# Own tokens turned to features in the gradient loop's last step, and the start of the second pass reordered

### Which function is being tuned?

```python
h = patches @ W.T + b                                   # own tokens
n = layernorm(h)
# one AdamW step on a two-layer memory, gradient over the tokens of all images
nWs, nbs = adamw_step(Ws, gWs), adamw_step(bs, gbs)
q = n @ Wq
a1 = q + silu(q @ nWs[0] + nbs[0])
h = h + a1 + silu(a1 @ nWs[1] + nbs[1])                 # tokens with what is recalled
x = layernorm(h)
u = rmsnorm(x, ln1_w)                                   # attention's input
q, k, v = heads(u @ wq.T), heads(u @ wk.T), heads(u @ wv.T)   # 4 query heads, 2 key heads, 16 wide
q, k = rope(q), rope(k)
y = softmax(causal(q @ k.T) / 4) @ v
x = x + y @ wo.T
x = x + top2_of_8_experts(rmsnorm(x, ln2_w))
h = h + x
```

### Which lines change?

In the loop's last step TensorE turns the own tokens `h` to features, and ScalarE saves them as `h_own`. VectorE adds them to layer 1's output (`with_1`) and layer 2's silu to that (`recall_2`); one product then centres the sum, where there were a turned copy of the centred tokens and two products more. GpSimd no longer makes the sum. The tokens with what is recalled are turned to token rows ahead of the variance, and VectorE copies them out; the residual stage turns the normalised tokens alone. VectorE's rope of the second image and TensorE's products behind it take other places in the order. Some PSUM banks change.

```diff
@@ -485,10 +491,12 @@
         SHIFT_BANK = [6, 4]
         SPREAD_BANK = [4, 0]
         XT_BANK = B_DZ
-        QUERY_BANK = [B_Z1, B_KMV]
+        H_BANK = [B_Z2, B_KMV]
+        QUERY_BANK = [B_Z1, 1]
+        H2_BANK = 6
         BIAS_BANK = 7
         XC_BANK, LAYER1_BANK, LAYER2_BANK, VAR_BANK = 0, 4, 2, 4
-        REST_BANK = [4, 6]
+        REST_BANK = 6
 
         def spread_rows(eng, copy, i, o, c):
 
...
@@ -587,22 +595,16 @@
             def residual():
 
                 pool.wait_ge(S["qx_zero"], OWN)
-                for c in range(2):
-                    cols = tok_cols(c)
-                    pool.wait_ge(S["a1_ready"], c + 1)
-                    if c:
-                        pool.wait_ge(S["recalled"], c)
-                    pool.wait_ge(S["recall_silu2"], c + 1)
-                    nc.gpsimd.tensor_tensor(recall_2[:, cols], recall_1[:, cols], silu_2[:, cols], ALU.add).then_inc(S["recalled"], 1)
-                yield
+                pool.wait_ge(S["smax_read"], 1)
                 for c in range(2):
                     cols = tok_cols(c)
                     pool.wait_ge(S["xc_saved"], c + 1)
                     pool.wait_ge(S["xrs_ready"], 2 + c + 1)
-                    pool.wait_ge(S["xln_ready" if c else "recalled"], 1 if c else 2)
+                    if c:
+                        pool.wait_ge(S["xln_ready"], c)
                     nc.gpsimd.tensor_tensor(xln[:, cols], xc[:, cols], rs_ln[:, cols], ALU.mult).then_inc(S["xln_ready"], 1)
-                yield
                 pool.wait_ge(S["xln_ready"], 2)
+                yield
 
             def maxima(i):
                 yield
...
@@ -805,6 +807,12 @@
                 if g >= 1:
                     same_half(B_DA, lambda r: w_w1t[r, :], dz2f[:, 0:GROUP_W[g - 1]], g - 1, True,
                               True).then_inc(S["da_ps"], 1)
+                    if g == GROUPS:
+                        for c, (t0, t1) in enumerate(CHUNKS):
+                            for t in range(t0, t1):
+                                last = nc.tensor.transpose(P[:, H_BANK[c], (t - t0) * TP:(t - t0 + 1) * TP],
+                                                           h_pair[:, t, :, :].rearrange("p i f -> p (i f)"), ident[0:TP, 0:TP])
+                            last.then_inc(S["h_ps"], 1)
                     if g >= 2:
 
                         pe.wait_ge(S["grad_added"], g - 1)
...
@@ -864,52 +872,51 @@
 
             pe.wait_ge(S["later_loaded"], 16 * len(LATER_LOADS))
 
-            def by_image(bank, weights, moving, c, first, last):
+            def by_image(bank, weights, moving, c, first=True, last=True):
 
                 for r in halves:
-                    ins = mm(P[r, bank + c, 0:width(c)], weights(r), moving[r, tok_cols(c)], start=first, stop=last)
+                    ins = mm(P[r, bank, 0:width(c)], weights(r), moving[r, tok_cols(c)], start=first, stop=last)
                 return ins
 
             for c in range(2):
-                by_image(QUERY_BANK[0], lambda r: wq_pair[r, r], xt, c, True, True).then_inc(S["query_ps"], 1)
-
-            for c, (t0, t1) in enumerate(CHUNKS):
-                for t in range(t0, t1):
-                    mm(P[:, XC_BANK + c, (t - t0) * TP:(t - t0 + 1) * TP], mid_pair[:, t, :, :].rearrange("p i f -> p (i f)"),
-                       ident[0:TP, 0:TP], start=(t == t0), stop=False)
+                by_image(QUERY_BANK[c], lambda r: wq_pair[r, r], xt, c).then_inc(S["query_ps"], 1)
             weights_split = S["weights_split"]
 
             def recall():
 
                 pe.wait_ge(S["nws_ready"], 1)
+                pe.wait_ge(S["h_saved"], 2)
                 for c in range(2):
                     pe.wait_ge(S["q_saved"], c + 1)
-                    by_image(LAYER1_BANK, lambda r: nws[r, 0, 0:D], queries, c, True, True).then_inc(S["recall1_ps"], 1)
+                    by_image(LAYER1_BANK + c, lambda r: nws[r, 0, 0:D], queries, c).then_inc(S["recall1_ps"], 1)
                 for c in range(2):
 
                     pe.wait_ge(S["a1_ready"], c + 1)
-                    by_image(LAYER2_BANK, lambda r: nws[r, 1, 0:D], recall_1, c, True, True).then_inc(S["recall2_ps"], 1)
-                for c in range(2):
-                    by_image(XC_BANK, lambda r: centre[r, :], recall_1, c, False, False)
+                    by_image(LAYER2_BANK + c, lambda r: nws[r, 1, 0:D], recall_1, c).then_inc(S["recall2_ps"], 1)
                 yield
 
             def memory():
 
                 for c in range(2):
-                    pe.wait_ge(S["recall_silu2"], c + 1)
-                    by_image(XC_BANK, lambda r: centre[r, :], silu_2, c, False, True).then_inc(S["xc_ps"], 1)
-                for c in range(2):
+                    pe.wait_ge(S["recalled"], c + 1)
+                    by_image(XC_BANK + c, lambda r: centre[r, :], recall_2, c).then_inc(S["xc_ps"], 1)
+                for c, (t0, t1) in enumerate(CHUNKS):
+                    for t in range(t0, t1):
+                        last = nc.tensor.transpose(P[0:TP, H2_BANK + c, (t - t0) * 128:(t - t0 + 1) * 128],
+                                                   recall_2[:, t * TP:(t + 1) * TP], ident)
+                    last.then_inc(S["h2_ps"], 1)
 
                     pe.wait_ge(S["xsq_ready"], c + 1)
-                    by_image(VAR_BANK, lambda r: con[r, C_MEAN + r.start:C_MEAN + r.stop], xsq, c, True,
-                             True).then_inc(S["xvar_ps"], 1)
+                    by_image(VAR_BANK + c, lambda r: con[r, C_MEAN + r.start:C_MEAN + r.stop], xsq, c).then_inc(S["xvar_ps"], 1)
                 yield
 
                 pe.wait_ge(S["attnw_ready"], 1)
                 for c in range(2):
 
                     pe.wait_ge(S["xa_ready"], c + 1)
-                    if c:
+                    if c == 0:
+                        pe.wait_ge(S["h2_saved"], 2 * OWN)
+                    else:
                         pe.wait_ge(S["xc_saved"], 2)
                         pe.wait_ge(S["xlog_ready"], 4)
                     for k in range(2):
...
@@ -958,26 +964,22 @@
 
             def residual():
 
-                for n, (src, ready) in enumerate(((recall_2, "recalled"), (xln, "xln_ready"))):
-                    for c, (t0, t1) in enumerate(CHUNKS):
-                        for i in range(OWN):
-                            pe.wait_ge(SP[i][f"rows{c}_ready"], 3)
-                        pe.wait_ge(S[ready], c + 1)
-                        for t in range(t0, t1):
-                            out = P[0:TP, REST_BANK[n] + c, (t - t0) * 128:(t - t0 + 1) * 128]
-                            last = mm(out, src[:, t * TP:(t + 1) * TP], ident, start=True, stop=bool(n))
-                            if not n:
-                                last = mm(out, ident[0:TP, 0:TP], h_pair[:, t, :, :].rearrange("p i f -> p (i f)"),
-                                          start=False, stop=True)
-                        last.then_inc(S["rest_ps"], 1)
-                    yield
+                for c, (t0, t1) in enumerate(CHUNKS):
+                    pe.wait_ge(SP[1][f"rows{c}_ready"], 2)
+                    pe.wait_ge(S["xln_ready"], c + 1)
+                    for t in range(t0, t1):
+                        last = nc.tensor.transpose(P[0:TP, REST_BANK + c, (t - t0) * 128:(t - t0 + 1) * 128],
+                                                   xln[:, t * TP:(t + 1) * TP], ident)
+                    last.then_inc(S["rest_ps"], 1)
+                yield
 
             def maxima(i):
 
 
                 pe.wait_ge(S["qx_zero"], OWN)
                 if i:
-                    pe.wait_ge(S["rest_saved"], 4)
+                    for c in range(2):
+                        pe.wait_ge(SP[1][f"rows{c}_ready"], 3)
                 pe.wait_ge(S["masks_ready"], 1)
                 pe.wait_ge(SP[i]["rows0_ready"], 3)
                 pe.wait_ge(SP[i]["rows1_ready"], 3)
...
@@ -1296,6 +1298,9 @@
             def recall():
 
                 for c in range(2):
+                    act.wait_ge(S["h_ps"], c + 1)
+                    copy(h_own[:, tok_cols(c)], P[:, H_BANK[c], 0:width(c)]).then_inc(S["h_saved"], 1)
+                for c in range(2):
                     act.wait_ge(S["query_ps"], c + 1)
                     copy(queries[:, tok_cols(c)], P[:, QUERY_BANK[c], 0:width(c)]).then_inc(S["q_saved"], 1)
                 for layer, (dst, bank, given, done) in enumerate(((silu_1, LAYER1_BANK, "recall1_ps", "recall_silu1"),
@@ -1333,17 +1338,21 @@
                 for c in range(2):
                     act.wait_ge(S["xa_ready"], c + 1)
                     copy(xc[:, tok_cols(c)], P[:, XC_BANK + c, 0:width(c)]).then_inc(S["xc_saved"], 1)
-                yield
                 for c in range(2):
                     inverse_roots(c, rs_ln, 4)
                 yield
 
             def prepare(i):
 
+                if i:
+                    yield
                 for c in range(2):
 
                     act.wait_ge(SP[i]["rope_done"], c + 1)
```

(64 more changed lines are left out.)

### Where does the old version spend its time?

One profiled execution on the slowest core, in us unless ns is written; L12 is line 12 of the kernel. 1 busy time (PEld: TensorE's weight loads), 2 busy tenths in 40 slices (PEclk: granted clock), 3 DMA queues, 4 the chain that ended last, 5 costly groups with the idle time before them and its releaser, 6 DMA issues.

```text
span 349.1 us, 9065 instructions; the slowest of 8 cores (340.4 to 349.1 us)
## 1 busy us (share of the span) xinstructions
PE 299.1 (86%) x3871; PEld 188.0 (54%) x3871; DVE 210.6 (60%) x441; ACT 189.4 (54%) x363; POOL 45.6 (13%) x68
## 2 busy tenths in 40 slices
PE   2797679999899985986899889988887997999996
PEld 1242146766667664624688555654445554665563
DVE  1236757887888875218656646763555766754552
ACT  1599667776777750174436244458666463544441
POOL 8001100000000000520002000121430221111211
PEclk9999699999999999598559859999999998999999
DMA  7998000000000000000000000000000000010000
GB/s 165 295 225 183 12 3 4 4 4 6 4 2 7 4 5 2 0 2 0 1 0 2 0 0 2 0 2 0 3 1 0 3 0 0 2 23 2 1 13 11
DMA packets 4376, 8.63 MB, mean 25 GB/s; under 512 B 2512, under 2 KB 3152, under 8 KB 4208
## 3 DMA queue, kind: packets, MB, share of 16 engines
q1 hardware_dynamic: 4336, 8.05, 9.8%
HBM read 7.65 MB, written 0.40 MB: 23 GB/s over the span
## 4 chain that ended last, share of the span: by engine, by line
PE 65%; DVE 17%; ACT 9%; issue 5%; DMA 3%; POOL 1%; SPq 0%; DVEq 0%; ACTq 0%
PE P L1132 10%; PE P L775 7%; PE P L994 6%; PE P L719 5%; PE P L762 4%; PE P L1154 4%; PE P L1157 4%; PE P L713 3%; PE P L1036 3%; PE P L1049 3%; DVE dz_rows L1583 3%; PE P L870 3%; DMA x1f<-in_patches 3%; DVE dsum L1546 2%; PE P L698 2%
## 5 line engine op out<-in xcount | busy, mean ns | idle before, releaser
L1709 DVE TENSOR_REDUCE mx<-P 112x1 f32<-112x336 f32 (+5 forms) x80 | 35.1, 481 | 19.4 <-PE P L997 15.4
L1450 ACT ACTIVATE su<-P 128x448 f32<-128x448 f32 (+3 forms) x48 | 23.9, 499 | 37.2 <-PE P L1132 34.8
L1132 PE MATMUL P<-xm,wmh 128*128 128x448 f32 (+3 forms) x96 | 35.9, 376 | 3.6 <-ACT su L1450 1.8
L1397 ACT ACTIVATE pt<-P 112x672 f32<-112x672 f32 (+3 forms) x44 | 26.1, 643 | 20.6 <-PE P L1036 20.4
L1822 DVE TENSOR_TENSOR hh<-su,P 128x448 f32<-128x448 f32 (+3 forms) x48 | 26.4, 561 | 11.6 <-ACT su L1450 10.7
L1132 PE MATMUL P<-xm,wml 128*128 128x448 f32 (+3 forms) x96 | 32.7, 343 | 0.0
L994 PE MATMUL P<-kx,qx 128*112 128x336 f32 (+4 forms) x80 | 29.7, 437 | 2.8 <-DVE mx L1709 1.4
L1210 ACT ACTIVATE si<-P,fraw 128x512 f32<-128x512 f32 (+1 forms) x26 | 17.4, 671 | 21.3 <-PE P L713 21.3
L775 PEld LDWEIGHTS P<-dz_rows,xs_rows 64*64 64x64 f32 x784 | 21.3, 133 | 10.4 <-DVE dz_rows L1583 10.4
L1132 PEld LDWEIGHTS P<-xm,wmh 128*128 128x128 f32 (+1 forms) x96 | 17.7, 185 | 16.5 <-issue 9.8
L775 PE MATMUL P<-dz_rows,xs_rows 64*64 64x128 f32 x784 | 24.4, 272 | 1.0 <-DVE dz_rows L1583 1.0
(11 more groups left out here) (236 smaller groups left out, 663.0 us busy)
## 6 DMA issues: line engine op xcount, KB each, us to landing
x1f<-in_patches SPq DMA_DIRECT2D x2, 768.0 KB, 12.9
mraw<-in_w SPq DMA_DIRECT2D x2, 724.0 KB, 20.6
x1f<-in_patches SPq DMA_DIRECT2D x1, 832.0 KB, 16.5
con<-in_con SPq DMA_DIRECT2D x1, 823.0 KB, 15.3
rope<-in_rope SPq DMA_DIRECT2D x1, 588.0 KB, 16.2
x1f<-in_patches SPq DMA_DIRECT2D x1, 512.0 KB, 9.2
own<-in_own SPq DMA_DIRECT2D x1, 392.0 KB, 11.3
w<-in_w SPq DMA_DIRECT2D x1, 384.0 KB, 19.5
```

What stands on the lines that cost most here:

```text
L1132: last = mm(P[0:m, b + n % 2, 0:width(c)], w[:, o:o + m], xm[j][:, tok_cols(c)], start=(w is wmh), stop=(w is wml))
L1397: nc.scalar.activation(pt[0:TP, kb % 2, 2 * hp:2 * hp + 2, q0:q1], P[0:TP, b:b + 2, unread:unread + q1 - q0], ACT.Exp, scale=float(HD) ** ...
L1450: nc.scalar.activation(su[0:r, n % 2, 0:w], P[0:r, 2 + n % 2, 0:w], ACT.Silu).then_inc(S["silu_done"], 1)
L1709: V.reduce_max(part, flat[0:TP, o:o + k1 - k0], axis=AX.X).then_inc(S["smax_read"], 1)
```

### How fast was the old version?

| | before |
|---|---|
| time, median of 3 runs | 350.61 us (349.9 to 351.06) |
| profiled execution, its own time | 350.84 us |
| its span on the slowest core | 349.1 us |
| spans of the 8 cores | 340.4 to 349.1 us |
| TensorE busy | 299.1 us (86%) |
| VectorE busy | 210.6 us (60%) |
| ScalarE busy | 189.4 us (54%) |
| GpSimd busy | 45.6 us (13%) |
| chain that ended last, by engine | PE 65%, DVE 17%, ACT 9%, issue 5% |

### What was expected?

The prediction took TensorE and the chain through it to bound the kernel where the change acts. Gains of 2 + 0 + 3 = 5 us gave 345.5 us, range 342 to 349.5.

### Did it help?

The edit saved 1.3% of the run time.

| | before | after |
|---|---|---|
| time, median | 350.25 us (348.72 to 351.06) | 345.72 us |
| ratio after to before, 95% interval | | 0.9874 (0.9832 to 0.9916) |
| span of the profiled execution, slowest core | 349.1 us | 343.2 us |
| spans of the 8 cores | 340.4 to 349.1 us | 339.6 to 343.2 us |

The kernel became faster by 1.3%, 4.4 us.

What follows compares the result with a forecast made beforehand.

Steps and rivals of the forecast that it cites:

- turning the own tokens earlier: Between updated weights and layer 1: 3.26 us leave the chain, up to 1.53 us come back; net gain about 2 us.
- the new sums: Up to the attention's input: 0.8 us off, offset by token-major transposes now ahead of the variance; net zero.
- the stretch of the score maxima: From first score block to last maximum: TensorE sheds work, VectorE sets the pace; less the later start, 3 us gained.
- held back layer 1: After the updated weights are ready at 143.46 us, TensorE turns the own tokens before layer 1: 3.26 us of the chain.
- come back in the loop's last step: Transposes stand ahead of the last gradient's turning, on the chain; up to 1.53 us of the gain is lost.
- sums on VectorE: In the 3.79 us stretch: one centring product lost, a wait for ScalarE's silu and a VectorE sum gained; 0.8 us off.
- new place of the token-major turning: Token-major transposes stand ahead of the variance; four of them cost about the same as the 0.8 us taken off.
- later start of the maxima: The second image's values move ahead of the first image's second spread and wait for rope; first maximum perhaps 3 us later.
- VectorE set the pace: In the score maxima: forty maxima of nearly half a microsecond take 19 to 20 us, against 27 before.
- the values that left the maxima: In the score maxima: TensorE sheds the second image's values and the first residual pass, 28 matmuls, about 3 us.
- The strongest way to a slower kernel: TensorE stays at the half clock through the maxima, the values' wait adds, both gains go: 352 us; slower had chance 0.09.

### Why was the prediction right, and where its terms were off?

The forecast was 345.5 us, as a sum of 2 us from turning the own tokens earlier, nothing from the new sums, and 3 us from the stretch of the score maxima. Measured were 345.72 us, a gain of 4.4. Both causes that it named were found, each a little smaller than said. That the time came so near is in part luck: over the runs some 3.0 us were gained in the mean of the 8 cores, and that the slowest core also came 1.4 us nearer to the mean was not in the forecast.

The main cause is the residual pass that left the stretch of the score maxima. There TensorE wrote score blocks and VectorE reduced them; in the middle of it stood 28 matmuls (3.3 us, 186.17 to 189.48 in the chain before) that turned the tokens with what is recalled, and VectorE waited. The ends of that piece of the chain (start, us, what; core 3), and the busy time of the engines in it:

```profile
186.17 0.44 PE P L968 x2
186.62 0.22 PE P L970 x2
...
189.26 0.22 PE P L970 x2
189.48 0.13 PE P L994
```

```profile
core 3: us, PE busy (x) PEld busy (x) DVE busy (x) ACT busy (x) POOL busy (x), PEclk, DMA share, GB/s
186.17:189.48 3.31, 3.31 (x31) 3.31 (x31) 0.96 (x3) 2.32 (x6) 1.71 (x2) 1.00 0.02 5
```

VectorE was busy for 0.96 of these 3.31 us. With the change in this pass and the new sums, and the other two parts left out, the kernel took 347.92 us against 350.97 (ratio 0.9923, 0.9895 to 0.9951), and the way from the attention's input to the last maximum fell from 40.45 to 37.47 us. In three pairs of kernels that differ in this pass alone it was worth 2.2 to 2.8 us on that way; its transposes cost 0.43 us ahead of the input.

The second cause is the own tokens. The forecast said that turning them to features held back layer 1 for 3.26 us after the updated weights were ready, and that up to 1.53 us come back in the loop's last step. The wait fell from 2.98 to 0.06 us (middle of 8 cores), and seven transposes took 0.82 us in the loop, which grew by 0.50. With this part and the new sums alone the kernel took 348.94 us against 350.58 (ratio 0.9961, 0.9928 to 0.9994): 1.4 us, where 2 were forecast. Against it stood that layer 1 then mostly began at the lower clock, which gave some 0.8 us back.

That the sums on VectorE (0.8 us less by the forecast) and the new place of the token-major turning (about as much more) cancel was lucky, since both were put at about twice what they measured. On cores at the same granted clock the way from layer 1 to the squares fell by 0.2 us at 1.00 (6.08 to 5.88) and by 0.4 where layer 1 began at 0.50 (7.03 to 6.67), and that from the squares to the attention's input rose by 0.43 (2.96 to 3.39). In the middle of the 8 cores 0.5 us were lost, since more of them began layer 1 at 0.50. The new sums were not run alone.

The forecast put the later start of the maxima at 3 us, by the second image's values ahead of the first image's second spread. It was 2.4 us (14.18 to 16.57 from the attention's input to the first block), and the chain shows those 14 matmuls, 2.82 us, where it said. It then had VectorE set the pace with 19 to 20 us for forty maxima; from the first block to the last maximum it took 21.59 us against 26.27, of them 20.3 from VectorE's first maximum on, and net of the later start 2.3 us were won where 3 were forecast. VectorE set the pace only in the second half: on the slowest core TensorE was busy 12.04 of the first 12.07 us, at a granted clock of 0.53, and VectorE 10.31 of the 10.35 us behind them.

One step was put less well. The forecast counted the values that left the maxima as a relief of TensorE beside the residual pass. It paid nothing: with rope and values put back in their old places, and all else of the change kept, the kernel took 346.13 us, no different within the intervals, and the last maximum came 37.84 us after the attention's input, against 38.16. What the values free inside the maxima they cost ahead of them. With the later rope and the new sums alone, two runs took 348.5 and 351.1 us against 350.7, no gain that shows.

Still open is how the parts act on each other. With the rope in its old place they add: 0.39% from the own tokens, 0.77% from the residual pass, 1.18% from both. With the later rope, own tokens turned late gave 350.1 us (ratio 0.9997) and residual passes left in the maxima 350.42 (0.9992), so either part alone shows no gain there, and the two together give the whole. Each ratio has an interval of 0.3 to 0.5% to either side; the later rope's cost beside the residual pass alone (0.9923 to 0.9997, 2.6 us) is outside it, that beside the own tokens alone (0.9961 to 0.9992) is not. The changed stretches show less: beside the residual pass the later rope added 1.4 us up to the last maximum, and none of the stretches explains the rest. Part of these differences lies in the metric. In the mean of the 8 cores' spans the kernels with one part left out are 2.5 and 3.3 us behind the change, in the slowest core 4.3 and 4.1. And part shows in work that is the same in all kernels, behind the last maximum: the 14 matmuls that turn the maxima took 1.65 us with the change and 2.87 in these two (middle of 8 cores), the two lengths that they have at the full and at the half clock. Whether that follows from the parts or from chance in the clock was not separated.

The strongest way to a slower kernel was that TensorE stays at the half clock through the maxima and both gains go. The clock did stay low for long: over the first 12 us of the maxima it was 0.53 in the mean. But VectorE, not TensorE, ended the stretch.

### What carries over to other kernels?

Where one engine feeds another through a few buffers, look for work of the feeding engine that stands between two of its feeds: moved to a place where that engine waits for something else, it can pay most of its length, here 2.2 to 2.8 of 3.3 us, until the fed engine sets the pace. Work that waits for nothing should not stand between a result that is waited for and its first user; a step of the loop before it may hold it for less than the wait was. A reordering that only swaps which of two waits comes first should be run by itself and beside each of the other parts: here it was worth nothing inside a change that gained 1.3%, and beside one of the two parts alone it cost 2.6 us.

### What did the runs show of the hardware?

A removed wait can leave the work behind it at the lower clock. Core 4 of the kernel after (first fence) and of the one with the own tokens put back behind the queries (second), in stretches of one microsecond around the updated weights; the column before the last two is the granted clock:

```profile
core 4: us, PE busy (x) PEld busy (x) DVE busy (x) ACT busy (x) POOL busy (x), PEclk, DMA share, GB/s
135.00:136.00 1.00, 0.49 (x16) 0.25 (x12) 0.27 (x1) 0.00 (x0) 0.00 (x0) 1.00 0.00 0
137.00:138.00 1.00, 1.00 (x9) 0.77 (x9) 0.00 (x0) 0.00 (x0) 0.00 (x0) 0.50 0.00 0
141.00:142.00 1.00, 0.97 (x5) 0.30 (x5) 0.14 (x1) 0.45 (x1) 0.80 (x1) 0.50 0.00 0
143.00:144.00 1.00, 0.56 (x4) 0.00 (x0) 0.27 (x1) 1.00 (x2) 1.00 (x2) 1.00 0.00 0
```

```profile
135.00:136.00 1.00, 0.42 (x16) 0.17 (x8) 0.35 (x1) 0.00 (x0) 0.00 (x0) 1.00 0.00 0
137.00:138.00 1.00, 1.00 (x9) 0.81 (x10) 0.00 (x0) 0.00 (x0) 0.00 (x0) 0.50 0.00 0
141.00:142.00 1.00, 1.00 (x6) 0.99 (x5) 0.06 (x1) 0.45 (x1) 0.88 (x1) 0.50 0.00 0
143.00:144.00 1.00, 1.00 (x9) 0.89 (x10) 0.00 (x0) 0.61 (x2) 1.00 (x2) 0.86 0.00 0
144.00:145.00 1.00, 1.00 (x8) 0.30 (x6) 0.00 (x0) 0.54 (x2) 1.00 (x1) 1.00 0.00 0
```

In both, TensorE was half idle in the loop's last step, the clock then fell from its full level (2.4 GHz) to the half (1.2 GHz), and it came back near 143 us. In the kernel after, layer 1 begins at 141.19 us and its first matmuls run at the half clock, 1.78 us; with the own tokens put back, those run there, and the same matmuls of layer 1 begin at 143.90 and take 0.92. In the first microsecond of layer 1 the granted clock was 0.50 on six of the 8 cores with the change (0.67 and 1.00 on the others), and 1.00 on all 8 with the tokens put back. In the middle of the 8 cores, 0.8 us (6.67 less 5.88 us from layer 1 to the squares) of the 2.2 us that the wait differs by was given back so.

Turning a 32-bit tile by the transpose instruction needs half of the instructions of a matmul with the identity. Seven tiles of the normalised tokens in the kernel after, groups by form (line, engine, operation, shapes, count, busy us and mean ns, idle):

```profile
L971 PE MATMUL P<-con,xln 128*112 128x128 f32 x7 | 0.9, 273 | 0.0
```

Before, the same seven tiles were 14 matmuls:

```profile
L968 PE MATMUL P<-con,xln 128*112 128x128 f32 x14 | 1.7, 272 | 0.0
```

The records overlap: seven of 273 ns take 0.9 us, so one among several costs about 0.13 us, or 0.12 by the 0.82 us of the seven in the loop. The Trainium skill, page "TensorE: Matmul & The Clock Gate", Part 4 (PE-mode transpose), gives about 275 ns for a transpose within a kernel, for 128 x 128 in bf16. This trace has the same figure for 32-bit data as the length of one record, 273 ns, but not as the price of one among several.
